# Second tile of a macaron block transposed on TensorE between pieces of the first R product; second FFN's first tile reordered; last residual loaded earlier

## The chip, the cores and the metric

The kernel runs on the 8 cores of one Trainium2 chip. Each core works on 2 of the 16 sequences, all cores run the same program, and they exchange nothing. The metric is device time in microseconds of the slowest core.

## The reference

Three sublayers follow each other, each with a layer norm ahead and a residual behind it. The first and the third share weights.

```python
def ffn(x):                                    # x: 16 x 2048 x 1024
    x_prev = concatenate([zeros, x[:, :-1]])   # the row before
    xr = mu_r * x + (1 - mu_r) * x_prev
    xk = mu_k * x + (1 - mu_k) * x_prev
    r = sigmoid(xr @ W_r.T)
    k = square(relu(xk @ W_k.T))
    return r * (k @ W_v.T)

def attn(x):                                   # x is the affine layer norm
    q, k, v = split(x @ qkv_w + qkv_b)
    k = k * sigmoid(x @ gate_w + gate_b)
    q, k = elu(q) + 1, elu(k) + 1
    a = (q @ k.T) * causal_mask
    return (a @ v) / (row_sum(a) + 1e-6)

x = x + 0.5 * ffn(layernorm(x))
x = x + attn(layernorm(x) * ln_g + ln_b)
x = x + 0.5 * ffn(layernorm(x))
```

## The kernel before

A core's 4096 rows are cut into 8 tiles of 512 rows, four for each sequence. There are 24 positions `p`: 0 to 7 are the first FFN on the tiles, 8 to 15 the attention, 16 to 23 the second FFN. Each tile has four blocks `b` of 128 rows.

Preparing tile n: VectorE takes the statistics of a block (L682, L684), GpSimd makes the reciprocal root (L486, L489), VectorE scales the block into `xn` (L693), and `xn` is transposed into `xT`, with the features on the partitions. The tile at position 0 is transposed on TensorE into PSUM (L226) and copied to `xT` by ScalarE (L542) and VectorE (L699); every other tile is transposed by DMAs issued from SyncE (L394). "Mixing" makes xk and xr from `xT` in 16 steps, each one ScalarE instruction (L556) and one of VectorE (L729), which hand two buffers to and fro: steps 0 to 7 make xk, 8 to 15 xr.

An FFN position is K, R and V on TensorE, each 8 PSUM banks of 8 matmuls of 512 columns. ScalarE empties K (L569 or L579, then the squares, L573 or L582) and R (tanh, L591); VectorE multiplies V by the tanh result (the "gate", L744) and adds the residual rows (L752, in halves for the very last block, L762). Each engine has its own hand-written order, and semaphores join them. PSUM banks go round: `Banks.take` gives bank `n % 8` and waits until its last content is released, so V's bank g waits for the tanh of R's bank g, and the next K's bank g for the gate of V's bank g.

The order at the start on TensorE is: transposes of tile 0, K0, R0, K1, V0, R1, V1, and from tile 2 on K, R, V in turn. K0 and R0 run with the contraction chunk `cc` outermost over 8 banks. Which tile is prepared while, is set by `prepared_at`:

```python
    return m - 1 if is_attn(m - 1) or m - 1 in (0, 2 * NT) else m - 2
```

So tiles 1 and 17 are prepared during positions 0 and 16, and tiles 2 and 18 too; other FFN tiles two positions ahead. In those two positions VectorE's order is: prepare n = p+1, mix it, prepare p+2, then the gates. ScalarE does all eight tanhs and then the mixing of tile p+1 there; elsewhere it sets pairs of mixing steps between tanhs 2 to 6.

SyncE issues the loads of rows to be normalized (`load_x`, into `xp` and into spare weight space), of residual rows (`load_xr`, into three buffers `xr` used in turn), the DMA transposes and the stores, in one hand-written order. GpSimd's queue carries the weights, converted to bf16 on the way (L493, L498, L503). At position 0, the rows of block 3 that are normalized lie in `xp[0]`, and the same rows are loaded again as residual into `xr[0]`, once the first store has left it. The last residual, block 3 at position 23, is loaded into `xr[2]` once the store of block 0 of that position has landed.

Of the kernel before, what the change touches and what calls it, by code (L numbers as in the profile page):

```python
# [50 lines left out]
class Banks:  # L51
# [3 lines left out]
    def __init__(self, nc):  # L55
        self.ps = [nc.alloc_psum_tensor(f"ps{b}", [128, 512], F32) for b in range(8)]
        self.full = [nc.alloc_semaphore(f"bank{b}_full") for b in range(8)]
        self.free = [nc.alloc_semaphore(f"bank{b}_free") for b in range(8)]
        self.n = 0
        self.at = {}  # L60

    def take(self, t, key):
        b, use = self.n % 8, self.n // 8
        self.n += 1
        self.at[key] = (b, use)
        if use:
            t.wait_ge(self.free[b], use)
        return self.ps[b]
# [30 lines left out]
def build_program():  # L99
# [86 lines left out]

    xp_s = [(xp[i][:], d_xp[i]) for i in range(NXP)]
    xs_s = [((xs1 + xs2)[i], d_xs[i]) for i in range(8)]
    x_home = {}
    for n in range(NPOS):  # L190
        for b in range(4):
            if n == 0:
                home = (xr[b][:], d_xr[b]) if b < NXR else xp_s[0]
            elif n <= NT:
                home = (xs_s[0:4] + xp_s)[(4 * (n - 1) + b) % 7]
# [12 lines left out]

    def rows(p, b):
# [10 lines left out]
    def pe_first_transposes(t):  # L220
        psb = [banks.take(t, ("T", 0, k))[:].bitcast(BF16) for k in range(4)]
        for b in range(4):
            t.wait_ge(v_norm, b + 1)
            for cc in range(8):
                k, c = divmod(cc, 2)
                op = t.transpose(out=psb[k][:, c * 512 + b * 128:c * 512 + (b + 1) * 128],  # L226
                                 in_=xn[:, b, cc * 128:(cc + 1) * 128], identity=idb[:])
                if b == 3 and c == 1:
                    banks.done(op, ("T", 0, k))
# [13 lines left out]
    def pe_first_r(t):  # L243
        ps = {}
        for cc in range(8):
# [12 lines left out]
    def pe_wx(t, key, w, jc, act, act_half=0):  # L258
        ps = banks.take(t, key)
        for cc in range(8):  # L260
            if act_half and cc == 4:
                t.wait_ge(act_xa, act_half)
            op = t.matmul(out=ps[:], lhsT=w[:, cc, jc * 128:(jc + 1) * 128], rhs=act[:, cc, :],  # L263
# [3 lines left out]
    def pe_xw(t, key, w, g, act):  # L267
        ps = banks.take(t, key)
        b, h = divmod(g, 2)
        for cc in range(8):  # L270
            op = t.matmul(out=ps[:], lhsT=act[:, cc, b * 128:(b + 1) * 128],  # L271
# [3 lines left out]
    def pe_k(t, p):  # L275
        if p == NT * 2:
            t.wait_ge(d_w2["w_fk"], 16)
        t.wait_ge(v_mix, 16 * ffn_no(p) + 8)
        for jc in range(8):
            pe_wx(t, ("K", p, jc), (wf1 if p < NT else wf2)["k"], jc, xkT)  # L280

    def pe_r(t, p):
        if p == NT * 2:
            t.wait_ge(d_w2["w_fr"], 16)
        t.wait_ge(v_mix, 16 * ffn_no(p) + 16)
        for g in range(8):
            pe_xw(t, ("R", p, g), (wf1 if p < NT else wf2)["r"], g, xrT)

    def pe_v(t, p):
# [4 lines left out]
        t.wait_ge(act_ka, 8 * ffn_no(p) + 8)  # L294
        for g in range(8):
            pe_xw(t, ("V", p, g), (wf1 if p < NT else wf2)["v"], g, ka1 if p == 1 else kaT)
# [59 lines left out]
    def tensor_program(t):  # L356
        t.wait_ge(d_idb, 16)
        pe_first_transposes(t)
# [15 lines left out]
    def load_x(sy, n, b):  # L374
        x, loaded, _, prior = x_home[n, b]
        if prior:
# [5 lines left out]
    def load_xr(sy, q):  # L382
        p, b = divmod(q, 4)
# [13 lines left out]
    def store(sy, p, b):  # L397
        q = 4 * p + b
# [4 lines left out]
        sy.dma_start(out=target(p)[rows(p, b), :], in_=xr[q % NXR][:]).then_inc(d_st[q % NXR], 16)  # L403

    def last_store(sy):
        p, b = NPOS - 1, 3
        x = xr[(4 * p + b) % NXR]
# [4 lines left out]

    def sync_ffn(sy, p):
        m = p + 2
        if p:
            for b in range(3):
                load_xr(sy, 4 * p + b)
        if p in (0, 2 * NT):
            if p:
                for b in range(3):  # L420
                    load_x(sy, m, b)
            for b in range(4):
                transpose_block(sy, p + 1, b)
            for b in range(3 if p else 0, 4):
                load_x(sy, m, b)
# [3 lines left out]
        transposes = m < NPOS and prepared_at(m) == p  # L429
        if p == 0:  # L430
            for b in range(4):
                transpose_block(sy, m, b)
        store(sy, p, 0)
        store(sy, p, 1)
        load_xr(sy, 4 * p + 3)
        store(sy, p, 2)
        if p and transposes:
# [4 lines left out]
        else:  # L442
            last_store(sy)

    def sync_attn(sy, p):
        n = p + 1
        for b in range(3):
            load_xr(sy, 4 * p + b)
# [10 lines left out]
        load_xr(sy, 4 * p + 3)  # L459
# [3 lines left out]
    def sync_program(sy):  # L463
        sy.dma_start(out=cols[:], in_=COLS).then_inc(d_cols, 16)
        load_xr(sy, 0)
        sy.dma_start(out=idb[:], in_=IDB).then_inc(d_idb, 16)
        load_xr(sy, 1)
        load_xr(sy, 2)
        load_x(sy, 0, 3)
        sy.dma_start(out=cmask[:], in_=CM).then_inc(d_cm, 16)  # L470
        for p in range(NPOS):
# [4 lines left out]
        for s in range(NXR):  # L476
            sy.wait_ge(d_st[s], 16 * len(range(s, 4 * NPOS - 1, NXR)))
# [28 lines left out]
    def gpsimd_program(g):  # L506
# [11 lines left out]
        for n in range(1, NPOS):  # L518
# [11 lines left out]
            if n == 2 * NT:  # L530
                banks.wait(g, ("K", n - 1, 7))
                load_w(g, "w_fk", wf2["k"], d_w2["w_fk"])
                g.wait_ge(d_xT, 64 * n)
# [4 lines left out]
    def act_first_xt(s, k):  # L538
        ps = banks.wait(s, ("T", 0, k))
        if k == 0:  # L540
            s.wait_ge(v_carry, 1)
        op = s.copy(out=xT[:, 2 * k:2 * k + 2, X0:X0 + TT],  # L542
                    in_=ps[:].bitcast(BF16).rearrange("p (c t) -> p c t", c=2))
        banks.release(op, ("T", 0, k))

    def act_mix(s, n, i):
# [3 lines left out]
        if n == 0:  # L550
            banks.evacuated(s, ("T", 0, cc // 2))
        elif i == 0:
            s.wait_ge(d_xT, 64 * n)
# [5 lines left out]
    def act_affine(s, n):  # L559
        s.wait_ge(d_xT, 64 * n)  # L560
# [43 lines left out]
    def act_ffn(s, p):  # L604
        n = p + 1
        mixes = n < NPOS and not is_attn(n)
        early = mixes and prepared_at(n) < p
        if p > 1:
            act_ka_of(s, p)
        for g in range(8):  # L610
            act_tanh(s, p, g)
            if early and 2 <= g < 6:
                act_mix(s, n, 2 * (g - 2))
                act_mix(s, n, 2 * (g - 2) + 1)
        if mixes:
            for i in range(8 if early else 0, 16):
# [45 lines left out]
    def scalar_program(s):  # L662
# [3 lines left out]
        act_first_xt(s, 0)  # L666
        act_first_xt(s, 2)
        for i in range(16):
            act_mix(s, 0, i)
# [16 lines left out]
    def v_normalize(v, n, b):  # L686
        q = 4 * n + b
        if b == 0 and n == 1:
            banks.wait(v, ("T", 0, 3))
# [303 lines left out]
```

## Time and profile before

| what | us |
|---|---|
| median of 3 runs | 1408.17 |
| lowest and highest run | 1406.45, 1450.51 |
| the profiled execution | 1407.29 |
| its span, core 6, the slowest | 1405.7 |
| spans of the eight cores | 1400.0 to 1405.7 |
| TensorE busy on core 6 | 1355.4 (96%) |
| VectorE busy | 851.7 (61%) |
| ScalarE busy | 603.5 (43%) |
| GpSimd busy | 118.6 (8%) |

The profiled execution lies 1.6 us above its slowest span. Times in the rows count from the start of a core's span. A matmul of 512 columns shows 379 ns as its mean duration, but matmuls overlap, and the time from one start to the next is what a sum needs. The granted clock is the share of TensorE's full clock that the chip granted: 1.00 is 2.4 GHz and 0.50 is 1.2 GHz.

### The profile page before, as it was taken

Reading aid. Unit: us, or ns where it says so; the run is one execution under the profiler, and the core shown is the slowest. Engines: PE = TensorE matmul, PEld = TensorE weight load, DVE = VectorE, ACT = ScalarE, POOL = GpSimd, SP = SyncE. Lnnn points to the kernel's source line nnn. Section 1 sums busy time; section 2 is a strip of 40 time slices with the busy share of each in tenths; the row PEclk is TensorE's granted clock in tenths of the full one; section 3 lists DMA queues with packets and bytes.
Section 4 is the critical chain, followed back from the end, with each engine's and each line's share of the span. In section 5 each row is a group of like instructions: output and inputs, shape, how many; then the busy total and the mean of one; then the engine's idle time right before and its main releaser. Section 6 shows DMA issues by size and latency. Waiting matters only on the chain.

```text
span 1405.7 us, 20929 instructions; the slowest of 8 cores (1400.0 to 1405.7 us)
## 1 busy us (share of the span) xinstructions
PE 1355.4 (96%) x6608; PEld 642.7 (46%) x6608; DVE 851.7 (61%) x1468; ACT 603.5 (43%) x980; POOL 118.6 (8%) x222
## 2 busy tenths in 40 slices
PE   4599999999999999999999999999999899999998
PEld 2244444444444454454554445454454344444443
DVE  6377866776376846447137674725634886667553
ACT  4354666656341414224214232422334465665552
POOL 3111111110010100001001010100101110110000
PEclk9899999999999999999999999999999999999999
DMA  8977888765524233140140605023498275565532
GB/s 189 188 166 233 231 217 225 191 209 135 143 103 115 96 106 93 44 165 16 31 165 16 195 23 179 25 50 146 88 167 284 80 224 184 173 195 150 150 120 75
DMA packets 141899, 196.23 MB, mean 140 GB/s; under 512 B 102496, under 2 KB 102496, under 8 KB 140256
## 3 DMA queue, kind: packets, MB, share of 16 engines
q1 hardware_dynamic: 138192, 171.57, 40.2%
q0 software_dynamic: 3600, 23.33, 9.6%
q8 instruction: 55, 0.90, 0.3%
q14 instruction: 52, 0.43, 0.1%
HBM read 141.65 MB, written 50.33 MB: 137 GB/s over the span
## 4 chain that ended last, share of the span: by engine, by line
PE 88%; DVE 4%; SPq 3%; DMA 2%; ACT 2%; issue 1%; POOL 0%; DVEq 0%; ACTq 0%; POOLq 0%
PE ps L263 37%; PE ps L271 34%; PE ps L342 8%; PE ps L324 8%; SPq L394 3%; DVE bst L682 2%; DVE RC L729 1%; ACT RC L556 1%; DMA xr<-x 1%; DMA xT<-xn 1%; ACT xT L563 0%; DMA xr<-y2s 0%; POOL rstd L489 0%; DMA y1s<-xr 0%; ACT RC L591 0%
## 5 line engine op out<-in xcount | busy, mean ns | idle before, releaser
L263 PE MATMUL ps<-xT,RA 128*128 128x512 bf16 x1536 | 333.1, 379 | 0.8 <-ACT xT L563 0.8
L729 DVE SCALAR_TENSOR_TENSOR RC<-xT,cols_s,RC 128x512 bf16<-128x512 bf16 x256 | 185.1, 747 | 127.1 <-ACT RC L556 127.1
L556 ACT ACTIVATE RC<-xT,cder 128x512 f32<-128x512 bf16 x256 | 175.8, 718 | 160.9 <-DVE RC L729 141.3
L263 PEld LDWEIGHTS ps<-xT,RA 128*128 128x128 bf16 x1536 | 149.9, 98 | 182.0 <-issue 2.3
L744 DVE SCALAR_TENSOR_TENSOR RB<-RC,ps 128x512 f32<-128x512 f32 x128 | 87.3, 685 | 84.7 <-PE ps L271 72.0
L631 ACT ACTIVATE RC<-ps,cder 128x512 f32<-128x512 f32 x64 | 43.9, 687 | 213.4 <-PE ps L263 213.4
L486 POOL TENSOR_SCALAR vare<-mv 128x1 f32<-128x1 f32 x96 | 31.4, 328 | 1088.7 <-DVE mv L684 1088.7
L342 PE MATMUL ps<-RB,RC 128*128 128x342 bf16 (+2 forms) x796 | 121.3, 312 | 0.0
L263 PE MATMUL ps<-RC,RA 128*128 128x512 bf16 x512 | 114.6, 385 | 4.6 <-DVE RB L744 4.6
L324 PE MATMUL ps<-RC,RB 128*128 128x512 bf16 (+3 forms) x640 | 119.0, 347 | 0.0
L263 PE MATMUL ps<-RC,RB 128*128 128x512 bf16 x448 | 99.3, 383 | 17.9 <-DVE RC L729 17.9
L271 PE MATMUL ps<-RA,RB 128*128 128x512 bf16 x512 | 111.8, 379 | 0.0
L271 PE MATMUL ps<-RA,xT 128*128 128x512 bf16 x512 | 111.8, 379 | 0.0
L271 PE MATMUL ps<-RA,RC 128*128 128x512 bf16 x512 | 111.8, 379 | 0.0
L591 ACT ACTIVATE RC<-ps 128x512 f32<-128x512 f32 x128 | 74.8, 595 | 74.5 <-PE ps L271 74.5
L271 PE MATMUL ps<-RB,RC 128*128 128x512 bf16 x448 | 97.8, 379 | 0.0
L271 PE MATMUL ps<-RB 128*128 128x512 bf16 x448 | 97.8, 379 | 0.0
L342 PEld LDWEIGHTS ps<-RB,RC 128*128 128x128 bf16 x796 | 77.3, 97 | 42.0
L579 ACT ACTIVATE RB<-ps 128x512 f32<-128x512 f32 x120 | 71.2, 593 | 58.7 <-PE ps L263 58.5
L651 ACT CAST RC<-ps 128x512 bf16<-128x512 f32 x48 | 28.1, 585 | 154.9 <-PE ps L324 154.9
L324 PEld LDWEIGHTS ps<-RC,RB 128*128 128x128 bf16 x640 | 60.0, 98 | 58.3
L752 DVE TENSOR_TENSOR xr<-RB,xr 128x1024 f32<-128x1024 f32 x63 | 76.9, 1220 | 13.0 <-DMA xr<-x 11.1
(78 smaller groups left out, 1274.0 us busy)
## 6 DMA issues: line engine op xcount, KB each, us to landing
xr<-x SPq DMA_DIRECT2D x32, 512.0 KB, 6.4
y1s<-xr SPq DMA_DIRECT2D x32, 512.0 KB, 3.3
xr<-y1s SPq DMA_DIRECT2D x32, 512.0 KB, 6.0
y2s<-xr SPq DMA_DIRECT2D x32, 512.0 KB, 3.2
xr<-y2s SPq DMA_DIRECT2D x32, 512.0 KB, 5.4
y<-xr SPq DMA_DIRECT2D x31, 512.0 KB, 3.0
xp<-y1s SPq DMA_DIRECT2D x28, 512.0 KB, 7.7
xp<-y2s SPq DMA_DIRECT2D x16, 512.0 KB, 7.8
```

Of the source, the lines that this page charges most:

```text
L263: op = t.matmul(out=ps[:], lhsT=w[:, cc, jc * 128:(jc + 1) * 128], rhs=act[:, cc, :], start=(cc == 0), stop=(cc == 7))
L271: op = t.matmul(out=ps[:], lhsT=act[:, cc, b * 128:(b + 1) * 128], rhs=w[:, cc, h * 512:(h + 1) * 512], start=(cc == 0), stop=(cc == 7))
L324: op = t.matmul(out=ps[:, lo:TT], lhsT=KT[:, cc, j * 128:(j + 1) * 128], rhs=qT[:, cc, lo:TT], start=(cc == 0), stop=(cc == 7))
L342: op = t.matmul(out=ps[c][:, 0:hi - lo], lhsT=aT[:, j, b * 128:(b + 1) * 128], rhs=Vb[:, j, lo:hi], start=(j == 4 * ti), stop=(j == last))
L394: sy.dma_start(out=xT[:, :, X0 + b * 128:X0 + (b + 1) * 128], in_=xn[:, b, :], transpose=True).then_inc(d_xT, 16)
L556: s.activation(out=u32[:, m % 2, :], in_=xT[:, cc, X0 - 1:X0 - 1 + TT], func=AF.Identity, scale=om[:, cc:cc + 1]).then_inc(act_u, 1)
L579: op = s.activation(out=rl32[:, jc % 2, :], in_=ps[:], func=AF.Relu)
L591: op = s.activation(out=th[:, g, :], in_=ps[:], func=AF.Tanh, scale=0.5)
L631: op = s.activation(out=ath[:, jc % 2, :], in_=ps[:], func=AF.Tanh, scale=0.5, bias=bgh[:, jc:jc + 1])
L729: v.scalar_tensor_tensor(out=dst[:, cc, :], in0=xT[:, cc, X0:X0 + TT], scalar=mu[:, cc:cc + 1], in1=u32[:, m % 2, :], op0=ALU.mult, op1=AL ...
L744: op = v.scalar_tensor_tensor(out=prod[:, g % 2, :], in0=th[:, g, :], scalar=1.0, in1=ps[:], op0=ALU.add, op1=ALU.mult)
L752: op = v.tensor_tensor(out=xr[q % NXR][:], in0=prod.rearrange("p s t -> p (s t)"), in1=xr[q % NXR][:], op=ALU.add)
```

## The change

Four parts.

1. TensorE also transposes tile 1. R0 is split: its first six banks run with `cc` outermost; ahead of chunk 4 come 16 transposes (into two banks, those that R0 does not use), after chunk 7 another 16 into the same two banks, and then R0's last two banks one by one. ScalarE and VectorE copy the results to `xT` and mix four steps after each half. The four DMA transposes of tile 1 are gone. `pe_first_r` takes its six banks ahead of its first matmul, where it took them one by one.
2. SyncE's start (`sync_first`): it waits for the last piece of the R weights, loads tile 2, issues the transposes of tile 2, the four stores of position 0, and only then loads tile 3. The residual of position 0, block 3, is taken from `xp[0]`, where the rows lie already, so that its second load is gone; the fourth block of later positions keeps its load. The homes of the loaded tiles move by three.
3. Position 16: VectorE prepares tile 18 ahead of mixing tile 17, and gates and mixing steps alternate as at other positions; ScalarE sets the mixing steps 0 to 7 after tanhs 4 to 7. The load of block 3 of tile 18 goes between the transposes of tile 17.
4. The last residual goes to `xp[0]`, and its load stands right behind the other residual loads of position 23. K, R and V wait for the steps that make their input one chunk at a time, in their first bank.

```diff
     def pe_first_r(t):
-        ps = {}
+        ps = [banks.take(t, ("R", 0, g)) for g in range(6)]
         for cc in range(8):
             t.wait_ge(v_mix, 8 + cc + 1)
             if cc % 2 == 0:
                 t.wait_ge(d_w0["w_fr"][cc // 2], 16)
-            for g in range(8):
+            if cc == 4:
+                pe_transposes(t, 1, (0, 1))
+            for g in range(6):
                 b, h = divmod(g, 2)
-                if cc == 0:
-                    ps[g] = banks.take(t, ("R", 0, g))
...
+        pe_transposes(t, 1, (2, 3), [banks.at["T", 1, k][0] for k in (0, 1)])
+        for g in (6, 7):
+            pe_xw(t, ("R", 0, g), wf1["r"], g, xrT)
...
     def act_first_two(s):
+        act_xt(s, 0, 0)
+        act_mix(s, 0, 0)
+        act_mix(s, 0, 1)
+        act_xt(s, 0, 2)
+        for i in range(2, 16):
+            act_mix(s, 0, i)
         act_first_ka(s)
-        for i in range(8):
+        act_xt(s, 1, 0)
+        for i in range(4):
             act_mix(s, 1, i)
-        for g in range(8):
+        act_tanh(s, 0, 0)
+        act_tanh(s, 0, 1)
+        act_xt(s, 1, 2)
+        for i in range(4, 8):
+            act_mix(s, 1, i)
+        for g in range(2, 8):
             act_tanh(s, 0, g)
...
+    def sync_first(sy):
+        sy.wait_ge(d_w0["w_fr"][3], 16)
+        for b in range(4):
+            load_x(sy, 2, b)
+        for b in range(4):
+            transpose_block(sy, 2, b)
+        for b in range(4):
+            store(sy, 0, b)
+        for b in range(4):
+            load_x(sy, 3, b)
...
+        if p == NPOS - 1:
+            load_last(sy)
...
+    def residual(p, b):
+
+        q = xr_no(p, b)
+        if (p, b) == (0, 3):
+            return xp[0][:], d_xp[0], 16
+        if (p, b) == (NPOS - 1, 3):
+            return xp[0][:], d_xp[0], 16 * (sum(h[1] is d_xp[0] for h in x_home.values()) + 1)
```

TensorE at the start of the program, before: the transposes of tile 0, K0, R0 (second argument `RC` is the mixed input), K1 and V0.

```order
L226 MATMUL ps<-idb,xn 128x128 x32
L238 MATMUL ps<-RC,RB 128x512 x64
L253 MATMUL ps<-RB,RC 128x512 x64
L263 MATMUL ps<-RC,RB 128x512 x64
L271 MATMUL ps<-RB 128x512 x64
```

TensorE at the same place in the changed kernel.

```order
L252 MATMUL ps<-idb,xn 128x128 x32
L264 MATMUL ps<-RC,RB 128x512 x64
L279 MATMUL ps<-RB,RC 128x512 x24
L252 MATMUL ps<-idb,xn 128x128 x16
L279 MATMUL ps<-RB,RC 128x512 x24
L252 MATMUL ps<-idb,xn 128x128 x16
L304 MATMUL ps<-RB,RC 128x512 x16
L294 MATMUL ps<-RC,RB 128x512 x64
L304 MATMUL ps<-RB 128x512 x64
```

R0's 64 matmuls now stand in pieces of 24, 24 and 16, with 16 transposes of tile 1 ahead of the second and of the third.

ScalarE there, before: K0 emptied, its squares, the mixing steps 0 to 7 of tile 1, eight tanhs of R0, steps 8 to 15.

```order
L569 ACTIVATE RC<-ps 128x512 x8
L573 ACTIVATE RB<-RC 128x512 x8
L556 ACTIVATE RC<-xT,cder 128x512 x8
L591 ACTIVATE RC<-ps 128x512 x8
L556 ACTIVATE RC<-xT,cder 128x512 x8
```

ScalarE there in the changed kernel.

```order
L618 ACTIVATE RC<-ps 128x512 x8
L622 ACTIVATE RB<-RC 128x512 x8
L591 COPY xT<-ps 128x2x512
L605 ACTIVATE RC<-xT,cder 128x512 x4
L640 ACTIVATE RC<-ps 128x512 x2
L591 COPY xT<-ps 128x2x512
L605 ACTIVATE RC<-xT,cder 128x512 x4
L640 ACTIVATE RC<-ps 128x512 x6
L605 ACTIVATE RC<-xT,cder 128x512 x8
```

Two copies out of PSUM came in, and two tanhs moved ahead of the second of them; the third tanh stands behind mixing step 7.

VectorE at position 16, before: the end of preparing tile 17, its mixing steps 0 to 7, the first statistics of tile 18.

```order
L684 BN_AGGR mv<-bst 128x2
L693 TENSOR_SCALAR xn<-RB,mv,rstd 128x1024 x2
L729 SCALAR_TENSOR_TENSOR RC<-xT,cols_s,RC 128x512 x8
L682 BN_STATS bst<-xp 128x6 x2
L684 BN_AGGR mv<-bst 128x2
```

VectorE there in the changed kernel: the last statistics of tile 18 and the scaling of its four blocks, the mixing steps 0 to 7 of tile 17, the first gate.

```order
L739 BN_STATS bst<-RB 128x6 x2
L741 BN_AGGR mv<-bst 128x2
L750 TENSOR_SCALAR xn<-xp,mv,rstd 128x1024 x3
L750 TENSOR_SCALAR xn<-RB,mv,rstd 128x1024
L788 SCALAR_TENSOR_TENSOR RC<-xT,cols_s,RC 128x512 x8
L803 SCALAR_TENSOR_TENSOR RB<-RC,ps 128x512
```

The preparation of tile 18 has moved from between mixing and the gates to ahead of the mixing.

## Rows read from the trace of the kernel before

**Rows 1.** Of all cores, span and mean granted TensorE clock.

```profile
core 3: 1404.4 us, clock 0.993
```

**Rows 2.** Timeline of TensorE, core 6, first 125 us: start, us, instructions, wait before.

```profile
19.04 1.01 PE L226 MATMUL ps<-idb,xn 128*128 128x128 bf16 x8 [0.65 <-DVE xn L693]
...
39.17 15.38 PE L253 MATMUL ps<-RB,RC 128*128 128x512 bf16 x64
72.46 15.39 PE L263 MATMUL ps<-RC,RB 128*128 128x512 bf16 x64 [17.91 <-DVE RC L729]
87.69 13.98 PE L271 MATMUL ps<-RB 128*128 128x512 bf16 x64
101.50 13.98 PE L271 MATMUL ps<-RB,RC 128*128 128x512 bf16 x64
...
123.89 1.46 PE L271 MATMUL ps<-RB,RA 128*128 128x512 bf16 x6 [1.50 <-ACT RC L591]
```

**Rows 3.** Chain of waits, core 6, first tiles: start, us, what.

```profile
41.70 16.95 SPq L394
...
102.19 3.23 DMA y1s<-xr
...
123.89 7.07 PE ps L271 x32
```

**Rows 4.** Timeline of ScalarE, core 6, first tiles.

```profile
19.55 1.93 ACT L542 COPY xT<-ps 128x1024 bf16<-128x1024 bf16 x2 [16.77 <-PE ps L226]
...
37.92 4.03 ACT L569 ACTIVATE RC<-ps 128x512 f32<-128x512 f32 x8 [3.44 <-PE ps L238]
41.75 4.32 ACT L573 ACTIVATE RB<-RC 128x512 bf16<-128x512 f32 x8
64.96 1.33 ACT L556 ACTIVATE RC<-xT,cder 128x512 f32<-128x512 bf16 x2 [18.89 <-DMA xT<-xn]
...
71.26 3.98 ACT L591 ACTIVATE RC<-ps 128x512 f32<-128x512 f32 x8
```

**Rows 5.** Timeline of VectorE, core 6, first tiles.

```profile
44.68 0.81 DVE L693 TENSOR_SCALAR xn<-RA,mv,rstd 128x1024 bf16<-128x1024 f32 x1 [0.85 <-POOL rstd L489]
...
82.58 1.29 DVE L682 BATCH_NORM_STATS2 bst<-xp 128x6 f32<-128x512 f32 x2
...
116.37 1.26 DVE L682 BATCH_NORM_STATS2 bst<-xp 128x6 f32<-128x512 f32 x2
...
121.04 1.41 DVE L729 SCALAR_TENSOR_TENSOR RC<-xT,cols_s,RC 128x512 bf16<-128x512 bf16 x2
```

**Rows 6.** One stretch, core 6: busy us by engine, granted clock, DMA share.

```profile
54.60:72.46 17.86, 0.00 (x0) 0.03 (x1) 5.66 (x8) 6.59 (x11) 0.00 (x0) 0.60 0.94 215
```

**Rows 7.** Groups of TensorE instructions by form, core 6, whole span: busy us, mean ns.

```profile
L324 PE MATMUL ps<-RC,RB 128*128 128x128 bf16 x64 | 4.9, 219 | 0.0
```

**Rows 8.** Transfers issued in the first 130 us, core 6, median us to landing.

```profile
xp<-x SPq DMA_DIRECT2D x7, 512.0 KB, 8.6
...
RB<-w_fv POOLq DMA_DIRECT2D x1, 2048.0 KB, 36.7
```

**Rows 9.** Timeline of GpSimd, core 6: issue of the first V weights.

```profile
22.64 0.61 POOL L493 DMA_DIRECT2D RB<-w_fv  x1
```

**Rows 10.** Timeline of TensorE, core 6, second FFN's first tile.

```profile
1107.41 16.72 PE L263 MATMUL ps<-RC,RA 128*128 128x512 bf16 x64 [4.63 <-DVE RB L744]
```

**Rows 11.** Timeline of VectorE, core 6, same stretch.

```profile
1096.72 1.28 DVE L682 BATCH_NORM_STATS2 bst<-xp 128x6 f32<-128x512 f32 x2
...
1106.59 0.68 DVE L744 SCALAR_TENSOR_TENSOR RB<-RC,ps 128x512 f32<-128x512 f32 x1
```

**Rows 12.** Timeline of VectorE, core 6, last residual.

```profile
1400.88 0.69 DVE L762 TENSOR_TENSOR xr<-RB,xr 128x512 f32<-128x512 f32 x1 [0.81 <-DMA xr<-y2s]
```

**Rows 13.** Timeline of TensorE, core 3, the same places.

```profile
40.57 15.38 PE L253 MATMUL ps<-RB,RC 128*128 128x512 bf16 x64
...
130.71 13.98 PE L263 MATMUL ps<-RC,RB 128*128 128x512 bf16 x64
```

**Rows 14.** The same, core 3, second FFN.

```profile
1106.94 15.66 PE L263 MATMUL ps<-RC,RA 128*128 128x512 bf16 x64 [4.63 <-DVE RB L744]
```

More of the change, by code:

```diff
@@ L217, in target, with pe_transposes @@
         return (Y1, Y2, Y)[p // NT]
-    def pe_first_transposes(t):
-        psb = [banks.take(t, ("T", 0, k))[:].bitcast(BF16) for k in range(4)]
+    def pe_transposes(t, n, ks=(0, 1, 2, 3), again=None):
+        psb = {k: banks.take(t, ("T", n, k), again and again[i])[:].bitcast(BF16)
+               for i, k in enumerate(ks)}
         for b in range(4):
[L223 to L229, printed above, removed]
+            t.wait_ge(v_norm, 4 * n + b + 1)
+            for k in ks:
+                for c in range(2):
+                    cc = 2 * k + c
+                    op = t.transpose(out=psb[k][:, c * 512 + b * 128:c * 512 + (b + 1) * 128],
+                                     in_=xn[:, b, cc * 128:(cc + 1) * 128], identity=idb[:])
+                if b == 3:
+                    banks.done(op, ("T", n, k))
     def pe_first_k(t):
@@ L428, in sync_ffn @@
                 load_x(sy, p + 3, b)
[L429 to L432, printed above, removed]
         store(sy, p, 0)
         store(sy, p, 1)
-        load_xr(sy, 4 * p + 3)
+        if p < NPOS - 1:
+            load_xr(sy, p, 3)
         store(sy, p, 2)
-        if p and transposes:
+        if m < NPOS and prepared_at(m) == p:
             for b in range(4):
@@ L606, in act_ffn @@
         mixes = n < NPOS and not is_attn(n)
-        early = mixes and prepared_at(n) < p
+        first = 2 if n < NPOS and prepared_at(n) < p else 4
         if p > 1:
@@ L611, in act_ffn @@
             act_tanh(s, p, g)
-            if early and 2 <= g < 6:
-                act_mix(s, n, 2 * (g - 2))
-                act_mix(s, n, 2 * (g - 2) + 1)
+            if mixes and first <= g < first + 4:
+                act_mix(s, n, 2 * (g - first))
+                act_mix(s, n, 2 * (g - first) + 1)
         if mixes:
-            for i in range(8 if early else 0, 16):
+            for i in range(8, 16):
                 act_mix(s, n, i)
@@ L687, in v_normalize @@
         q = 4 * n + b
-        if b == 0 and n == 1:
-            banks.wait(v, ("T", 0, 3))
+        if b == 0 and n in (1, 2):
+            banks.wait(v, ("T", n - 1, 3))
         elif b == 0 and n:
-            v.wait_ge(d_xT, 64 * (n - 1))
+            xt_landed(v, n - 1)
         v.wait_ge(g_rstd, q + 1)
@@ L770, in v_ffn @@
                 v_prep(v, n, step)
+        if later:
+            for b in range(4):
+                v_stats(v, m, b)
+            for b in range(4):
+                v_normalize(v, m, b)
+        if mixes:
             banks.wait(v, ("K", p, 7))
@@ L773, in v_ffn @@
                 v_mixing(v, n, i)
[L774 to L792 removed]
+        elif n < NPOS:
+            v_affine(v, n)
+        if mixes:
             banks.wait(v, ("R", p, 7))
@@ L797, in v_ffn @@
                 v_gate(v, p, g)
-                if mixes and p:
+                if mixes:
                     v_mixing(v, n, 8 + g)
@@ L878, in v_av @@
     def v_av(v, p, b):
-        q = 4 * p + b
         cols = av_cols(p)
+        x, loaded, value = residual(p, b)
         if len(cols) == 3:
```

212 lines of the change are left out of this document (114 added, 98 removed).

## The prediction

> **What bounds the kernel now.** The table says TensorE: 1355.4 us busy of a span of 1405.7. So an edit pays only where TensorE stands still, runs at its lower clock, or has already finished. I read its timeline first. Four such places matter. Ahead of K1 it waits 17.91 us [rows 2]; in V1 it waits 1.50 us, for a tanh [rows 2]; at position 16, ahead of K17, 4.63 us, for a gate of VectorE [rows 10]; and behind its last matmul there is a tail, in which the last residual waits 0.81 us for its rows [rows 12]. The reader should see two things more. First, the clock: matmuls at full rate come one V or R (64 of them) every 101.50 - 87.69 = 13.81 us, or 0.216 us each [rows 2], but K1 took 87.69 - 72.46 = 15.23. The granted clock had come down to a mean of 0.60 in the wait before it [rows 6], so much of it at 1.2 GHz. K17 shows 16.72 us where an undisturbed block shows 13.98 [rows 2, 10]. Second, the chain of waits names SyncE inside the first wait: one DMA transpose of tile 1 held its queue for 16.95 us [rows 3]. VectorE had the last block of tile 1 scaled by 44.68 + 0.81 = 45.5 us [rows 5]; mixing began at 64.96 [rows 4].
>
> **R0 and the transposes.** The changed R0 asks for six banks before its first matmul. ScalarE empties K0 from 37.92 on, one bank every 0.5 us [rows 4], so six are free at 41.0; before, R0 started at 39.17 but could pass its eighth bank only at about 42. Its first 24 matmuls take 24 x 0.216 = 5.2 us, to 46.2, when tile 1 is scaled. Then 16 transposes. Their price has two bounds: 8 took 1.01 us at the start [rows 2], so 2.0 us for 16; 64 ordinary matmuls of 128 columns within dense work were busy 4.9 us [rows 7], so 1.2 us. These follow dense matmuls, so I take 1.2 and keep 2.0. The second 24 matmuls end at 52.6, the second 16 transposes at 53.8.
> The copies they wait on are in time: ScalarE ends its squares at 41.75 + 4.32 = 46.1 [rows 4], its copy (two took 1.93, so 0.97) ends at about 48.5. Four mixing steps take half of 71.26 - 64.96 = 6.3 us, and the first two tanhs end near 52.9 to 53.9, under the transposes.
> R0's last 16 matmuls end at 53.8 + 3.5 = 57.3. But K1's first bank held R0's bank 2, whose tanh stands behind mixing step 7. ScalarE: copy from 53.8 to 54.8, four steps 3.15 us to 58.0, tanh (3.98 / 8, and its latency) to 58.6. So TensorE waits 1.3 us, and K1 starts at 58.6 in place of 72.46: **13.9 us**. A wait of 1.50 us left the clock alone (the next 32 matmuls took 7.07 us, 0.22 each [rows 3]), so K1 gives back 15.23 - 13.81 = **1.4**. V0 starts at 72.4, gain 15.3; V1 would end at 58.6 + 4 x 13.81 = 113.9 without further waits.
>
> **Where that stall goes: V1.** SyncE's order matters, as its DMAs move too. The four transposes of tile 1 and the second load of block 3's rows go. Tile 2 is loaded from about 48 us, beside the V weights, which were issued at 22.64 and took 36.7, to 59.3 [rows 8, 9]. If tile 2's four loads (8.6 us to land) held these up by all of their time, they would land at 68, still ahead of V0 at 72.4: hidden, with 4 us of cover. VectorE reaches the statistics of tile 2 at 82.58 - 71.26 - 1.0 (two tanhs fewer ahead) + 57.9 = 68.2 [rows 4, 5], and the rows are there.
> Tile 3 is now loaded behind all four stores of position 0. V0 ends at 86.2; gate and residual of block 3 take some 2.2 us, so its store is issued at 88.5. Two blocks of tile 3 can load at once; the other two follow in order, and the first of them must wait 3.23 us for the store [rows 3] because its buffer is the one stored: 91.8. Landing lies between the 3.23 us of a lone store and the 8.6 of loads among others [rows 3, 8]; with four in flight I take 7.6, so 99.4. The statistics of the last block start one block (1.5 us) later at 100.9. Before, they started at 116.37 and mixing at 121.04, 4.67 us later [rows 5]; now mixing starts at 105.6. V1's fifth bank went on at 123.89, 2.85 us behind that mixing [rows 2, 5], because its tanh stands behind four steps. So it now goes on at 108.4, where TensorE wants it at 113.9 - 6.9 = 107.0: a wait of 1.4 us in place of 1.50. K2 starts at 108.4 + 7.07 = 115.5. Before it was 123.89 + 7.07 = 130.96. **15.4 us** for the whole start; 17.1 if tile 3 comes early, 13 if its loads take 10 us. Behind K2 the order is as it was, one position after the other, without waits in either.
>
> **Position 16.** Before, VectorE prepared tile 18 from 1096.72 to the first gate at 1106.59 [rows 11], while TensorE stood still. That preparation moves to about 1078, where VectorE was idle behind tile 17's scaling; its last scaling has to wait for tile 17's transposes, until about 1087. Mixing steps 0 to 7 take 6.5 us from there, and the first gate comes at about 1095, seven us ahead of K17. Gates and steps of eight banks alternate at 2 us each, K17 asks for one every 1.73, and the seven us cover that. V16's banks need tanhs 5 to 7, which now stand between steps: they follow mixing by 1.7 us a pair, and TensorE wants them from 1097 on. Gain: 4.63, and the clock, 16.72 - 13.98 = 2.74: **7.4 us**. Bounds: 4.6, if the clock falls anyway, and 7.4.
>
> **The last residual.** Its rows are there long before. The 0.81 us wait [rows 12] shrinks to the 0.17 to 0.24 that VectorE always shows between dependent steps: **0.6 us**. The rest of the tail (two half residuals, the store) stays. One load moved ahead hides under position 23. The waits by chunk in K, R and V can only let a first bank start earlier; where they never waited, nothing.
>
> **Sum.** On core 6: 15.4 + 7.4 + 0.6 = 23.4 us, span 1382.3. But the slowest core may be another. Core 3 took 1404.4 [rows 1]; it started R0 1.4 us later (40.57 against 39.17) and K2 at 130.71 [rows 2, 13]. By the same steps, 1.4 later, its K2 starts at 116.9: 13.8 us. Its position 16 gives 4.63 + 15.66 - 13.98 = 6.3 [rows 14], its tail 0.8. Together 20.9, span 1383.5. With the 1.6 us between span and time: **1385.1 us** for a profiled execution of 1407.29; that is 22 us, or 1.6%, off. The profiled execution lies 0.9 us under the median shown, so a median may as well be 1386; I stay with 1385.1. About 2% (28 us, so 1380.0) is what a measurement of this kernel tells from no change.
>
> **A rule that speaks against it.** The eight transposes at the start took 126 ns each [rows 2]. The Trainium skill (TensorE: Matmul & The Clock Gate, Part 4: PE-mode transpose) gives about 275 ns for one within a kernel, and says that transposes do not count as activity that holds the clock up. By 275 ns the 32 would cost 8.8 us instead of 2.4, and the time would be near 1391; here the row is taken.
>
> **Rivals.**
> *Tile 3 is late.* A DMA transpose held SyncE's queue for 16.95 us while weights were landing [rows 3]. If one of tile 2's, issued from 72 us on beside the next weights, does the same, SyncE comes to the stores at 92 to 93 in place of 88.5, and the wait in V1 grows by 4 to 5: 1389.6. For it: the one row. Against: by then the V weights are down.
> *The clock falls among the transposes.* 48 us to K1 at 1.2 GHz: the second 24 matmuls cost 5.2 more, the transposes 0.8, and R0's last 16 then end later than ScalarE by 2.1; K1 recovers as before, 1.6. Together 9.7 us: 1394.8. For it: K1 and K17 show what recovery costs. Against: the pieces between are dense matmuls. It is the rule above that would bring this about.
> *Position 16 does nothing:* if tile 17's transposes land late, the scaling of tile 18 stands ahead of mixing, and the gate comes no earlier than before. Then 6.3 us stay: 1391.4.
> *Better than the sum:* tile 3 early on all cores and no core starting late as core 3 did: 1379.5.
> *Slower than before:* the granted clock. Core 3's mean was 0.993 [rows 1], what is missing lying in the waits. If eight cores that wait less are granted less in their dense work, each 1% costs 13.5 us of the 1355 busy; from 1.6% on (a granted clock under 0.98 in the dense stretches) the gain is gone, and at 2.5% the time is 1419. Nothing in the rows shows it: blocks one after another keep 13.81 us.
>
> **How the numbers follow.** The sum as it stands, within 1381 to 1389: 0.64. Tile 3 late 0.15, clock among the transposes 0.07, position 16 nothing 0.05, better 0.07, slower 0.02. The range of 1379 to 1393 takes in the first, tile 3 late, position 16 and half of the better case. Only the better case and the low edge pass 1380.0: faster by over 2% 0.08, within 0.90, slower by over 2% 0.02.
>
> **What would show it.** Right: R0 in three pieces with two groups of 16 transposes of 1 to 2 us; K1 at about 58.6 us on core 6 behind a wait of 1.3 on a tanh; K1 in 13.8; a wait near 1.4 in V1; K2 at 115 to 116; no wait ahead of K17, and K17 in 13.98; no DMA wait at the last residual. Wrong: a new wait at V0 for its weights, a granted clock under 1 in R0 or K1, V1 waiting over 4 us, or waits of TensorE in positions 2 to 7, which I hold for none.

## The result, and the profile after

The changed kernel took 1390.35 and 1392.97 us (another execution on record 1391.2), against 1406.45 and 1408.17 before: ratio 0.9888, 95% interval 0.9859 to 0.9916. These times and every median below leave out the executions in which the cores of one die were granted a lower clock, as now and then happens with every version (1428.52 and 1442.48 here, with which the median of four reads 1410.74). So the change gains some 16 us (0.0112 x 1408), which is less than 2%; the prediction was 22 us. The profiled execution took 1392.97 us, 14.3 less than the 1407.29 before, with a span of 1391.4. Busy TensorE changed little; what went is standing still.

Read the cores first (span, mean granted clock). Before, they lay between 1400.0 and 1405.7; now they lie 9 us apart, in two groups, and the slowest is core 7, which had been the fastest.

```profile
core 0: 1382.9 us, clock 0.999
...
core 3: 1382.1 us, clock 0.999
...
core 6: 1390.9 us, clock 0.996
core 7: 1391.4 us, clock 0.996
```

TensorE's timeline on core 7, to be laid beside [rows 2] (start, us, instructions, wait before). It shows the three pieces of R0 with the transposes between, K1 at 60.25 where core 6 had 72.46 before, and a new long wait in the middle of V1:

```profile
41.27 7.03 PE L279 MATMUL ps<-RB,RC 128*128 128x512 bf16 x24 [1.99 <-ACT RC L618]
48.14 1.06 PE L252 MATMUL ps<-idb,xn 128*128 128x128 bf16 x16
49.03 5.34 PE L279 MATMUL ps<-RB,RC 128*128 128x512 bf16 x24
54.21 1.06 PE L252 MATMUL ps<-idb,xn 128*128 128x128 bf16 x16
55.10 3.62 PE L304 MATMUL ps<-RB,RC 128*128 128x512 bf16 x16
60.25 13.97 PE L294 MATMUL ps<-RC,RB 128*128 128x512 bf16 x64 [1.53 <-ACT RC L640]
74.06 13.98 PE L304 MATMUL ps<-RB 128*128 128x512 bf16 x64
...
101.69 7.07 PE L304 MATMUL ps<-RB,RA 128*128 128x512 bf16 x32
116.12 9.04 PE L304 MATMUL ps<-RB,RA 128*128 128x512 bf16 x32 [7.36 <-ACT RC L640]
125.00 9.23 PE L294 MATMUL ps<-RC,RB 128*128 128x512 bf16 x42
```

The same places on core 3 answer to [rows 13]. There the first 24 matmuls take 5.34 us, and V1's wait is the shortest of all cores:

```profile
39.78 5.34 PE L279 MATMUL ps<-RB,RC 128*128 128x512 bf16 x24 [1.99 <-ACT RC L618]
44.95 1.06 PE L252 MATMUL ps<-idb,xn 128*128 128x128 bf16 x16
...
57.07 13.97 PE L294 MATMUL ps<-RC,RB 128*128 128x512 bf16 x64 [1.53 <-ACT RC L640]
...
108.73 7.07 PE L304 MATMUL ps<-RB,RA 128*128 128x512 bf16 x32 [3.15 <-ACT RC L640]
115.63 13.98 PE L294 MATMUL ps<-RC,RB 128*128 128x512 bf16 x64
```

By core, 0 to 7, V1 waits 3.8, 3.8, 5.7, 3.2, 4.9, 3.9, 5.9 and 7.4 us, and the second half of V1 takes 7.07 us on cores 0 and 3 and 8.6 to 9.8 on the others. From K17 to the end both groups are alike: 1391.4 - 1096.39 = 295.0 us on core 7, 1382.1 - 1087.12 = 295.0 on core 3. The 9.4 us between their K2 starts (125.00 and 115.63) are the 9.3 between their spans.

What V1 waits for is in core 7's chain of waits (start, us, what). It is the chain that the prediction priced: store of block 3, load of tile 3's third block into the same buffer, statistics, mixing, tanh.

```profile
90.32 1.24 DVE xp L811
91.62 9.47 DMA y1s<-xp
101.16 5.83 DMA xp<-x
107.08 1.30 DVE bst L739 x2
...
113.26 0.76 DVE RC L788
...
115.39 0.59 ACT RC L640
```

The store took 9.47 us to land; the lone store of [rows 3] took 3.23. The granted clock (the number behind the five engines) on core 7, in the first 24 matmuls of R0, in the wait of V1, in the half of V1 behind it, and at position 16:

```profile
41.30:48.00 6.70, 6.70 (x24) 2.71 (x25) 2.65 (x5) 4.73 (x10) 1.61 (x3) 0.75 1.13 186
109.00:116.00 7.00, 0.00 (x0) 0.00 (x0) 6.50 (x11) 1.90 (x4) 2.73 (x5) 0.81 0.97 328
116.10:125.00 8.90, 8.88 (x33) 3.60 (x34) 7.82 (x12) 6.45 (x11) 0.00 (x0) 0.77 1.00 225
1082.00:1096.00 14.00, 14.00 (x67) 6.33 (x66) 12.86 (x20) 8.63 (x14) 0.00 (x0) 1.00 0.39 146
```

So part of R0's first piece and of V1's second half ran at 1.2 GHz: 7.03 - 5.34 = 1.7 us and 9.04 - 7.07 = 2.0 us.

Who shared the DMA engines with the store? The queues on core 7 from 84 to 92 us (packets, MB, share of the 16 engines), and then what was issued from 78 to 92 us:

```profile
q0 software_dynamic: 110, 0.77, 59.8%
q1 hardware_dynamic: 1183, 0.78, 40.2%
```

```profile
y1s<-xr SPq DMA_DIRECT2D x3, 512.0 KB, 10.5
RA<-w_g POOLq DMA_DIRECT2D x1, 1024.0 KB, 11.8
y1s<-xp SPq DMA_DIRECT2D x1, 512.0 KB, 9.5
```

The first half of the attention's gate weights (`w_g`, on GpSimd's queue, issued at 78.82) held the engines for 60% of the time while the three stores ahead of the last one should have left. Their median from issue to landing was 10.5 us, and the last store stood behind them. The Trainium skill (DMA: Bandwidth & Descriptors, Queues, rings and completion order) says that a DMA engine takes turns between the queues that have work, a whole packet of several descriptors at a time. Both queues did move data side by side here, but no run tests that rule: the bytes are nearly equal, the packets as the profile counts them (110 and 1183) are not.

Position 16 on core 7, where [rows 10] and [rows 14] had a wait of 4.63 and a K17 of 16.72 or 15.66. TensorE:

```profile
1096.39 13.98 PE L294 MATMUL ps<-RC,RA 128*128 128x512 bf16 x64
```

VectorE there, last scaling of tile 18 and first gate, and then its last residual of the kernel, beside [rows 11] and [rows 12]:

```profile
1082.80 0.81 DVE L750 TENSOR_SCALAR xn<-RB,mv,rstd 128x1024 bf16<-128x1024 f32 x1
...
1089.98 0.68 DVE L803 SCALAR_TENSOR_TENSOR RB<-RC,ps 128x512 f32<-128x512 f32 x1
```

```profile
1386.48 0.69 DVE L819 TENSOR_TENSOR xp<-RB,xp 128x512 f32<-128x512 f32 x1 [0.17 <-DVE RB L803]
```

The gate stands 6.4 us ahead of K17, nobody waits, and the last residual waits 0.17 us in place of 0.81.

### The profile page after: what moved, and what is told of

Read it like the earlier page. It is cut to its first block, busy times and chain, and to the rows that moved or that the text cites. A ratio compares the mean times of both kernels' runs of the same rounds, so it can differ in the third digit from the quotient of the medians.

```text
span 1391.4 us, 21345 instructions; the slowest of 8 cores (1382.1 to 1391.4 us)
## 1 busy us (share of the span) xinstructions
PE 1356.3 (97%) x6640; PEld 644.8 (46%) x6640; DVE 853.9 (61%) x1470; ACT 605.8 (44%) x982; POOL 117.1 (8%) x222
## 4 chain that ended last, share of the span: by engine, by line
PE 93%; DVE 2%; DMA 2%; issue 1%; ACT 1%; POOL 1%; SPq 0%; DVEq 0%; ACTq 0%; POOLq 0%
PE ps L294 38%; PE ps L304 36%; PE ps L375 8%; PE ps L357 8%; PE ps L264 1%; PE ps L279 1%; DMA y1s<-xp 1%; DVE bst L739 1%; DVE RC L788 1%; DMA xr<-x 1%; DMA xp<-x 0%; ACT RC L605 0%; DVE RB L803 0%; DVE xr L811 0%; SPq L429 0%
## 5 line engine op out<-in xcount | busy, mean ns | idle before, releaser
L294 PE MATMUL ps<-RC,RA 128*128 128x512 bf16 x512 | 111.8, 379 | 0.0
L304 PE MATMUL ps<-RB,RC 128*128 128x512 bf16 x464 | 101.4, 379 | 0.0
L304 PEld LDWEIGHTS ps<-RA,xT 128*128 128x128 bf16 x512 | 50.1, 98 | 60.4
```

## The experiments

Beside these runs the kernel before had medians of 1407.96 to 1408.41 us. Ratios are to it.

**The changed kernel once more.** No edit; it gives the base that the others are compared with.

> The changed kernel once more, as the measure for the runs beside it. In its first profile V1 waited 3.2 to 7.4 us on the eight cores (7.4 on core 7) ahead of its fifth bank, and K2 started 8 to 9 us later on the slow cores than the plan of the prediction. Both theories expect the same here: waits in V1 between 3 and 8 us, a time of 1390 to 1393.

Measured: 1393.35 us (1392.31 to 1393.46), ratio 0.9887 (0.9866 to 0.9909). V1 waits on every core, 2.6 to 7.2 us, and now core 2 is the slowest (7.18) and core 5 the fastest (2.57). Which core suffers changes from run to run; that one suffers does not. The first piece of R0 took 7.03 us on cores 4 and 6, and 5.34 on the others; in the first execution it had been slow on 1, 4, 5, 6 and 7.

**Tile 3 ahead of the stores.** Loads of tile 3 into homes that need no store, and issued first.

```diff
-                home = (xp_s[1:] + xs_s[0:4] + xp_s[:1])[(4 * (n - 2) + b) % 7]
+                home = (xp_s[1:] + xs_s[0:4])[(4 * (n - 2) + b) % 6]
...
         for b in range(4):
+            load_x(sy, 3, b)
+        for b in range(4):
             store(sy, 0, b)
-        for b in range(4):
-            load_x(sy, 3, b)
```

> Tile 3 gets buffers that are free once tile 2 is scaled (never the one in which block 3's residual is made), and its four loads are issued ahead of the four stores of position 0. Theory 1 (the load of tile 3's third block stands behind the store of position 0's last block, and both in a busy stretch of DMA): the statistics of tile 3 start right after the last residual, mixing of tile 2 starts about 6.5 us after it, the wait in V1 falls below 1 us on every core, the time falls by 4 to 8 us against the changed kernel. Theory 2 (the DMA engines are full from 80 to 110 us, whatever the order): the loads land as late or the stores and weights behind them do, the wait in V1 stays over 3 us, the time stays.

Measured: 1384.44 us (1384.08 to 1387.07), ratio 0.983 (0.9807 to 0.9853), 8.9 us under the changed kernel. No core waits in V1, and K1 to K2 takes 55.25 us on all, four blocks at full clock. Core 3's TensorE:

```profile
58.66 13.97 PE L294 MATMUL ps<-RC,RB 128*128 128x512 bf16 x64 [1.53 <-ACT RC L640]
...
100.10 13.98 PE L304 MATMUL ps<-RB,RA 128*128 128x512 bf16 x64
113.92 13.98 PE L294 MATMUL ps<-RC,RB 128*128 128x512 bf16 x64
```

What was issued on that core from 76 to 96 us (median us to landing):

```profile
RA<-w_g POOLq DMA_DIRECT2D x1, 1024.0 KB, 11.6
RA<-x SPq DMA_DIRECT2D x2, 512.0 KB, 11.7
...
y1s<-xp SPq DMA_DIRECT2D x1, 512.0 KB, 13.7
```

The transfers are no faster; the last store is even slower, at 13.7. But nobody waits for it. So V1's wait, with the clock behind it, is due to tile 3 coming late: take that away, and both are gone. Why tile 3 came late is the next question.

**Only the homes.** The first of the two edits alone: no load of tile 3 waits for a store, but all are issued behind the four stores.

> As the run before, but the order stays: tile 3 is loaded behind the four stores, now with no buffer that depends on a store. Theory 1 in its narrow form (the wait for the store's landing is what counts): the third block lands with the first two, some 98 to 102 us, the wait in V1 falls by 3 to 5 us. Theory 1 in its wide form (the place behind the stores costs too): a wait of 2 to 4 us stays. Theory 2: no change.

Measured: 1391.93 us, ratio 0.988 (0.9854 to 0.9905), as the changed kernel. V1 waits 2.3 to 7.4 us. On core 3 all four loads are issued by 92.2 us, and VectorE still waits 9.17 us for the first:

```profile
98.81 1.29 DVE L739 BATCH_NORM_STATS2 bst<-RA 128x6 f32<-128x512 f32 x2 [9.17 <-DMA RA<-x]
...
102.83 1.29 DVE L739 BATCH_NORM_STATS2 bst<-xp 128x6 f32<-128x512 f32 x2 [0.93 <-DMA xp<-x]
```

So the wait for the store's landing, on which the prediction put the delay, is one link only. Without it the loads lie in a full queue behind two megabytes of stores: 12.0 us for the `xp` ones on this core. What counts is the place behind the stores, not the buffer alone.

**Two blocks ahead.** The homes of the changed kernel; blocks 0 and 1 of tile 3 ahead of the stores, 2 and 3 behind.

```diff
+        for b in range(2):
+            load_x(sy, 3, b)
         for b in range(4):
             store(sy, 0, b)
-        for b in range(4):
+        for b in range(2, 4):
             load_x(sy, 3, b)
```

> Only the order changes: the loads of tile 3's first two blocks stand ahead of the four stores of position 0, the other two behind them as in the changed kernel, one of them into the buffer that the last store empties. If the store's landing before the third load were all, this would change nothing (V1 waits 3 to 7 us). If the full queue were all, this would give half of what moving all four loads gave. I expect that the third block still comes late, since the store now has two more loads ahead of it: a wait in V1 of 4 to 8 us, the time of the changed kernel, within 2 us.

Measured: 1392.51 us, ratio 0.989 (0.9875 to 0.9906); V1 waits 2.0 to 6.2, where 4 to 8 was expected. VectorE now waits 6.9 to 9.4 us for the third block instead of for the first. Half of the order brings nothing: the statistics of the last block set mixing, and that block is as late as before.

**The gate weights one tile later.** The first half of `w_g` is issued with the second, at 107.57 us on core 7 and no longer at 78.82.

```diff
-                load_w_half(g, ("w_g", "w_k", "w_q", "w_v")[i // 2], i % 2)
+                if i == 1:
+                    load_w_half(g, "w_g", 0)
+                if i:
+                    load_w_half(g, ("w_g", "w_k", "w_q", "w_v")[i // 2], i % 2)
```

> The first half of the G weights is issued by GpSimd one tile later, so that no weights are landing when position 0 is stored and tile 3 is loaded. If these weights are what fills the DMA engines there, the last store lands in 3 to 5 us in place of 9, and the wait in V1 falls to 0 to 2 us: the time falls by 4 to 7 us. If it is the kernel's own loads and stores, or what the other cores draw from memory, the store still takes over 7 us, and the wait stays. The DMA transposes of tile 2 should take less as well.

Measured: 1388.31 us (1387.22 to 1389.4), ratio 0.9858 (0.9841 to 0.9876), 4 us under the changed kernel by the ratios and 5 by the medians. Transfers issued on core 7 from 78 to 96 us:

```profile
y1s<-xr SPq DMA_DIRECT2D x3, 512.0 KB, 2.6
RA<-x SPq DMA_DIRECT2D x2, 512.0 KB, 7.9
xp<-x SPq DMA_DIRECT2D x2, 512.0 KB, 7.6
y1s<-xp SPq DMA_DIRECT2D x1, 512.0 KB, 3.6
```

The stores land in 2.6 and 3.6 us in place of 10.5 and 9.5, and V1 waits 0.6 to 3.5 in place of 3.2 to 7.4, with 7.07 us behind it on seven of the eight cores. What the prediction assumed (3.23 for the store, 7.6 for the load) is near what one gets without those weights: the last store lands in 2.9 to 3.9 us on the eight cores. The wait is shorter but, against the expectation of 0 to 2 us, not gone, so these weights are about half of it: 4 to 5 us where the loads ahead of the stores brought 8.9. The four DMA transposes of tile 2 took SyncE 7.31 us as before, so the weights had not been what paced them.

**R0's banks one by one.** The six banks are taken in chunk 0, as before the change, and nothing else.

```diff
-        ps = [banks.take(t, ("R", 0, g)) for g in range(6)]
+        ps = {}
...
+                if cc == 0:
+                    ps[g] = banks.take(t, ("R", 0, g))
```

> R0 takes its six banks one by one in its first chunk, as the kernel before did. Theory: its wait of 1.99 us ahead of the first matmul goes, and with it the fall of the clock that cores 6 and 7 showed (24 matmuls in 7.03 us in place of 5.34); but the banks are free no earlier, so K1 starts 0 to 1 us earlier on cores 0 and 3 and 1 to 2.5 us earlier on cores with the slow start; the wait in V1 takes part of it back. The time falls by 0 to 2 us. Rival: the clock falls for another reason (the transposes, or chance), and 7.03 us stay on some cores.

Measured: 1391.58 us (1391.09 to 1392.98), ratio 0.9877 (0.9851 to 0.9903). K1 starts at 56.4 to 58.0 us on all cores, the wait ahead of R0 is gone and no first piece took 7.03 (5.9 to 6.2 us, as it now waits for single banks in between), and V1 gives it all back by waiting 4.4 to 8.2 us. Core 7:

```profile
56.35 13.97 PE L296 MATMUL ps<-RC,RB 128*128 128x512 bf16 x64 [1.53 <-ACT RC L642]
...
109.68 9.22 PE L306 MATMUL ps<-RB,RA 128*128 128x512 bf16 x32 [4.82 <-ACT RC L642]
```

K1 is 3.9 us earlier than on core 7 of the changed kernel; 1.4 of that is K0, which ended at 37.9 in place of 39.3 in this execution. In the start of the changed kernel, then, what comes sooner only waits longer: tile 3 is the bound there.

**The kernel before with part 3 alone** (orders of VectorE, ScalarE and SyncE at position 16; the start and the last residual as before).

> The kernel before with part 3 of the change alone (position 16). The sum of the prediction gives 4.6 us of wait and 1.7 to 2.7 of clock ahead of and in K17: 6.3 to 7.4 us less than the kernel before. Rival: the gate ahead of K17 comes as late, and nothing changes.

Measured: 1401.15 us, ratio 0.9946 (0.9921 to 0.9971), that is 7.3 us less than the median beside it, 1408.41, with an interval from 4 to 11. The profiled execution took 1405.72, because R0 on core 6 waited 6.34 us for the last R weights; position 16 has no wait there either. TensorE on core 3, with nothing ahead of K17 where [rows 14] had 4.63:

```profile
1102.83 13.98 PE L263 MATMUL ps<-RC,RA 128*128 128x512 bf16 x64
```

**Tile 3 ahead and banks one by one.** The edits of the second and the sixth experiment together.

> The changed kernel with tile 3 loaded ahead of the four stores (other homes) and R0's banks taken one by one again; ScalarE's order untouched. It separates the two edits that stand together in the version with the tanhs sooner. If the wait ahead of R0 and the clock that falls behind it on some cores are worth what their rows say (1.5 to 2 us of wait, 1.7 of clock on cores 6 and 7) now that V1 no longer waits, K1 starts at 56.4 to 58.2 us on all cores, K2 55.25 later, and the time is about 1382.5 (1384.4 measured without the lazy banks). If K1 is bound by ScalarE's tanh behind mixing step 7, K1 starts no earlier where R0 ran at full clock, and only the slow cores gain: 1383 to 1384.

Measured: 1381.26 us (1381.2 to 1381.36), ratio 0.9791 (0.9745 to 0.9836). K1 starts at 56.3 to 57.8 us, K2 55.25 later. The bank edit, worth at most 1.8 us beside the changed kernel, whose runs overlap with it, is worth 3.2 beside the one with tile 3 ahead: its gain now reaches the end. The gain is not only on the cores that had lost clock: on core 3 it now takes 44.58 - 38.54 = 6.0 us from K0's end to the first transposes of R0, where the changed kernel took 44.95 - (39.78 - 1.99) = 7.2 at full clock. K1 starts 12.1 us behind these transposes in both (56.69 and 57.07), so what stands between moves with them, and the second reading of the expectation falls.

**The same, and tanhs 2 and 3 ahead of the second copy.**

```diff
-        act_tanh(s, 0, 0)
-        act_tanh(s, 0, 1)
+        for g in range(4):
+            act_tanh(s, 0, g)
         act_xt(s, 1, 2)
...
-        for g in range(2, 8):
+        for g in range(4, 8):
             act_tanh(s, 0, g)
```

> Tile 3 ahead of the stores, R0's banks taken one by one, and the tanhs 2 and 3 of R0 ahead of the second copy and mixing steps 4 to 7. With the wait in V1 gone, K1's start carries to K2: the wait of 1.53 us ahead of K1 should go or turn to a shorter one on the mixing, and R0's of 1.7 to 2.0 us shrink by 1 or so. I expect 1 to 3 us less than with tile 3 ahead alone, 1382 to 1383. Rival: VectorE's mixing, delayed by the tanhs, becomes what K1 waits for, or V1 waits again since all of position 1 is earlier: no gain.

Measured: 1380.08 us (1379.63 to 1381.34), ratio 0.9804 (0.9783 to 0.9826). Core 3:

```profile
54.47 1.72 PE L296 MATMUL ps<-RC,RB 128*128 128x512 bf16 x7
56.48 12.46 PE L296 MATMUL ps<-RC,RB 128*128 128x512 bf16 x57 [0.29 <-DVE RC L790]
...
110.22 5.13 PE L296 MATMUL ps<-RC,RB 128*128 128x512 bf16 x23
```

K1's wait of 1.53 for the tanh is gone. What stays is the pace of mixing, which delays the eighth matmul. From R0's first transposes to K2 core 3 takes 66.2 us in place of 67.4, or 1.2 less, which is also the difference of the medians; the ranges of the two overlap, so the times alone don't tell them apart.

**The same, and the gate weights later.**

> The fastest version so far (tile 3 ahead of the stores, R0's banks one by one, tanhs 2 and 3 ahead of the second copy) and the first half of the attention's G weights issued one tile later. With tile 3 ahead of the stores no TensorE wait hangs on what those weights share the queues with, so nothing is left to gain: 1380.7, within 1. If the weights still slowed loads that somebody waits for, 1 to 2 us less; if the later weights now arrive late at position 8, a wait for a weight there and a longer time.

Measured: 1380.09 us (1379.88 to 1380.6), ratio 0.9783 (0.9737 to 0.9829). As expected, within 1 us of the version without: with tile 3 ahead of the stores nobody waits for what those weights slow down. It lies 28 us under the kernel before and 13 under the changed one; it and the version without this edit (1380.08) are not told apart.

**VectorE's old order at position 16**, alone, in the changed kernel.

```diff
-        if later:
+        if later and p != 2 * NT:
...
             for i in range(8):
                 v_mixing(v, n, i)
+            if p == 2 * NT:
+                for step in range(4):
+                    v_prep(v, m, step)
```

> The changed kernel with VectorE's order at position 16 alone put back (tile 18 is prepared between mixing of tile 17 and the gates); SyncE's and ScalarE's orders stay as changed. If VectorE's order is what gave the 7 us of position 16, TensorE waits 4 to 5 us ahead of K17 again, K17 takes 16 to 16.7, and the time is about 1400. If the place of ScalarE's mixing or SyncE's load had given part of it, the wait is below 3 us, and the time near 1396.

Measured: 1397.94 us (1395.79 to 1401.25), ratio 0.9922 (0.9897 to 0.9947): 4.6 us over the changed kernel. Core 6's TensorE, and the first statistics of tile 18 on its VectorE:

```profile
1097.72 2.32 PE L294 MATMUL ps<-RC,RA 128*128 128x512 bf16 x8 [2.18 <-DVE RB L803]
```

```profile
1086.91 1.28 DVE L739 BATCH_NORM_STATS2 bst<-xp 128x6 f32<-128x512 f32 x2
```

The wait ahead of K17 came back at 1.1 to 2.8 us on cores 0, 2, 3 and 6, not 4 to 5; the other four have at most 0.2 there and short waits for gates inside K17. On core 6 K17 reaches to 1113.21 - 1097.72 = 15.5. So the first reading, that all was VectorE's order, falls: that order is worth about 4.6 of the 7.3. The rest shows in the second row: mixing ends 8.6 us ahead of V16's end (1095.54, from 1097.72 - 2.18); in [rows 10, 11] it was 1102.78 - 1096.72 = 6.1. ScalarE's first mixing step of tile 17 on core 6, in the kernel before and in this run:

```profile
1089.57 1.32 ACT L556 ACTIVATE RC<-xT,cder 128x512 f32<-128x512 bf16 x2
...
1079.63 1.33 ACT L605 ACTIVATE RC<-xT,cder 128x512 f32<-128x512 bf16 x2 [2.39 <-DMA xT<-xn]
```

Before, it waited for nothing but its turn behind the eighth tanh (the last one began at 1089.07), 13.2 us ahead of V16's end. Here it stands behind the fifth, waits for the DMA transposes, and begins 15.9 us ahead. SyncE had issued the transposes 20.8 us ahead of V16's end before (by 1081.98) and 19.0 here (by 1076.58), so its order did not help. By the traces, then, the 2.5 us come from ScalarE's order; no run changed that alone.

## Why the prediction was right or wrong

**R0 and the transposes: right in mechanism, 1.7 us of clock missed.** Three pieces, 16 transposes in 1.06 us (1.2 taken), copies in time, a wait of 1.53 (1.3) on the tanh behind mixing step 7, K1 in 13.97, so 1.4 given back. R0 started at 41.27 on core 7 and 41.26 on core 6, for 41.0. But the wait ahead of it, 1.99 us, which asking for all six banks makes, cost something that the sum put at nothing: on five of the eight cores the first 24 matmuls took 7.03 us, so K1 started at 60.23 on core 6 and not at 58.6. On core 3 it started at 57.07, 3.2 us before core 6: 1.7 because its clock held, and 1.5 because K0 had ended sooner there. "A wait of 1.50 us left the clock alone" held for the wait at K1. The sum held another wait, of some 1.8 us from the old start of R0 at 39.17 to 41.0, and gave its clock no price.

**The failed step: where the stall goes, by the price of one store.** The prediction had V1 wait 1.4 us and K2 start at 115.5 on core 6. Measured there: a wait of 5.89, a second half of 9.80, K2 at 124.26. The 8.8 us are 1.6 of the late K1, 4.5 of the wait and 2.7 of clock. On core 7 the chain gives the terms one by one. Store issued at 91.62 for 88.5: K1 was 1.65 late, and the other 1.5 is VectorE, which came from preparing tile 2 only at 79.71 and then needed 2.93 us for two gates and a residual, four times over; the sum had let it follow TensorE. Store landed in 9.47 for 3.23, or 6.2 more. Load in 5.83 for 7.6, or 1.8 less. Together 107.0 for 99.4. Behind it everything is as said: mixing 4.67 us after the last statistics began (108.59 to 113.26), TensorE 2.86 later. Store and load together took 11.0 to 15.3 us on the eight cores for 10.8 taken, and no core got less. The step that failed is thus the price of the store, taken from a lone one, "lands 3.23 later". Moving the start 14 us sooner put four stores beside the gate weights, and that overlap was never priced; without those weights the stores took 2.6 and 3.6 us. The second term put at nothing is the clock: 1.7 us in R0 and 2.7 behind V1's wait on core 6. That times of 1390 to 1393 us lie inside the range of 1379 to 1393 is no merit of the sum, which missed K2 by 8.8 us.

Of the rivals this is "tile 3 is late", given 0.15 and 1389.6. Its time was nearer than the forecast's, its mechanism was not what happened: the four DMA transposes took SyncE 7.30 us together and held nothing up (on core 7).

**"Behind K2 without waits": right.** No wait of TensorE stands in positions 2 to 7, and from K17 to the end cores 3 and 7 both take 295.0 us.

**Position 16: right in the gain.** No wait, K17 in 13.98; 7.4 us predicted on core 6, and 7.3 between the medians with this part alone. The gate came 6.4 us ahead of K17 on core 7 but only 3.2 on core 6 (1092.68 against 1095.92), for seven said. The scaling did wait for tile 17's transposes, 1.47 us on core 7 and 2.55 on core 6. By the run with VectorE's old order, its move is worth some 4.6 of this and the rest goes with ScalarE's order, which the prediction did not price apart. The rival "does nothing" is out.

**The last residual: right.** 0.17 for 0.81. It had no run to itself, but the end of the program shows its worth: from K17 to the end core 3 took 1404.4 - 1106.94 = 297.5 us before, 1398.6 - 1102.83 = 295.8 with part 3 alone (1398.6 is its span there), and 295.0 with the last residual too. The first step is K17's clock, the second, 0.8 us, is what the sum had for this core.

**V0's weights: right, hidden.** V0 starts without a wait on all cores.

**The clock rule.** Sixteen transposes took 1.06 us, 66 ns each as the row counts and 0.89 / 16 = 56 ns from start to start, and the 24 matmuls behind them 5.34 us, which is full clock. The Trainium skill (TensorE: Matmul & The Clock Gate, Part 4: PE-mode transpose) gives about 275 ns. By that, as an estimate, the second piece of R0 on core 7 would have started 3.5 us later. The measurement decides, and the granted clock stayed at 1.00 on that core from 48 to 60 us, with all 32 transposes in it. The clock did fall in R0, but ahead of the transposes, behind a wait; that the time came out near the 1391 worked out from that page is chance.

**The slowest core.** Summing for cores 6 and 3 was not enough: core 3 met its sum and more (22.3 us gained for 20.9), and 6 and 7 made the time. That core 3 met it is luck: the 1.4 us by which it had started R0 late did not come again, K1 stood 2.9 us ahead of its sum, and a wait of 3.15 in V1 for 1.4 took back only a part. Before, core 7 was the fastest at 1400.0 and gained 8.6.

**Slower than before, by the granted clock:** no sign; on core 7 the stretch from 125 to 350 us keeps 1.00, and blocks one after another 13.81 us.

## What to carry to other kernels

When a stall goes, the transfers behind it move in time too: price each at what it takes beside whatever is in flight at its new time, and take a lone transfer's landing as near the best case, not as the value. Issue loads that an engine waits for ahead of stores that nobody waits for, and give them buffers that no store holds: the buffers alone, or half of the order alone, brought nothing here, both together 9 us. Moving the weights that ran beside the stores brought 4 to 5 us by itself, and nothing more once the loads stood ahead. And make the sum for several cores, because the metric takes the one whose transfers came out worst.

## What the runs showed of the hardware

A 1 MB weight load on GpSimd's queue took 60% of the DMA engines' time for half of the bytes, and stretched stores of 512 KB from 2.6 us to 10.5 (core 7, with that load later and as it was). A wait's length alone does not tell whether TensorE's clock falls: of two waits of 3.77 us in V1 of one execution, the 32 matmuls behind took 7.07 us on core 0 and 8.75 on core 1; of the 1.99 us waits ahead of R0, some were followed by 5.34 us and some by 7.03; the waits of 1.53 ahead of K1 were followed by 13.97 (once 14.02) on every core of every profiled version that has them. Transposes of 128x128 on TensorE, 56 ns from start to start between dense matmuls, left the clock at 1.00 (core 7, 48 to 60 us).
